# Moving the preparation and expert pieces of an attention pipeline to other steps, with the query and key projections in halves

**Profile.** One profiled execution on the slowest core, in us unless ns is written; L12 is line 12 of the kernel. 1 busy time (PEld: TensorE's weight loads), 2 busy tenths in 40 slices (PEclk: granted clock), 3 DMA queues, 4 the chain that ended last, 5 costly groups with the idle time before them and its releaser, 6 DMA issues. The chain is left out here.

```text
span 516.3 us, 9625 instructions; the slowest of 8 cores (514.2 to 516.3 us)
## 1 busy us (share of the span) xinstructions
PE 466.7 (90%) x3066; PEld 147.8 (29%) x3066; DVE 436.9 (85%) x612; ACT 353.2 (68%) x737; POOL 197.6 (38%) x384
## 2 busy tenths in 40 slices
PE   7789989998999999999999999999999766998975
PEld 3122222232232232223222221222234631212533
DVE  5699998999899889889988998999995538884486
ACT  3028888788888878888888888788875121878321
POOL 5836233624644172355318334712135142111123
PEclk9799999999999999999999999999999989799999
DMA  1423311032012103201420311031000014000000
GB/s 41 97 56 113 80 39 32 8 85 64 6 43 75 43 3 90 50 22 29 109 63 3 87 44 32 23 79 38 4 13 1 1 28 96 3 2 3 1 1 20
DMA packets 25921, 20.99 MB, mean 41 GB/s; under 512 B 8392, under 2 KB 23440, under 8 KB 25872
## 3 DMA queue, kind: packets, MB, share of 16 engines
q1 hardware_dynamic: 24912, 19.59, 15.7%
q10 hardware_dynamic: 960, 0.79, 0.7%
HBM read 4.43 MB, written 0.26 MB: 9 GB/s over the span
## 5 line engine op out<-in xcount | busy, mean ns | idle before, releaser
L1501 DVE TENSOR_REDUCE negmax<-ps_s 128x2 f32<-128x1024 f32 x288 | 339.5, 1212 | 27.0 <-PE ps_s L1252 25.6
L1060 ACT ACTIVATE prob<-ps_ring 128x512 f32<-128x512 f32 x576 | 306.9, 604 | 58.4 <-PE ps_ring L1256 52.9
L1256 PE MATMUL ps_ring<-qkx 64*128 64x512 bf16 x576 | 185.6, 387 | 18.2 <-DVE negmax L1501 11.9
L1274 PE MATMUL ps_pv<-prob,vx 128*32 128x512 f32 (+1 forms) x1256 | 156.6, 575 | 1.0 <-ACT prob L1060 0.9
L1260 PE MATMUL ps_s<-qkx 64*128 64x512 bf16 x288 | 113.0, 392 | 6.5 <-DMA qkx<-parts 4.0
L1252 PE MATMUL ps_s<-qkx 64*128 64x512 bf16 x288 | 110.3, 383 | 0.0
L1256 PEld LDWEIGHTS ps_ring<-qkx 64*128 64x128 bf16 x576 | 41.8, 93 | 194.1 <-DVE negmax L1501 80.3
L687 POOL TENSOR_TENSOR negparts<-negmax,one 128x16 bf16<-128x16 f32 (+1 forms) x40 | 8.5, 213 | 170.7 <-DVE negmax L1501 161.2
L1194 PE MATMUL ps_pv<-zeros,identb 128*128 128x512 bf16 x125 | 37.5, 426 | 9.7 <-POOL identb L893 2.6
L1070 ACT ACTIVATE negT<-ps_ring 64x128 bf16<-64x128 bf16 (+1 forms) x38 | 10.3, 271 | 43.5 <-PE ps_ring L1297 42.6
L1274 PEld LDWEIGHTS ps_pv<-prob,vx 128*32 128x32 f32 x1256 | 25.7, 109 | 42.2 <-issue 34.8
(11 more groups left out here) (269 smaller groups left out, 439.4 us busy)
## 6 DMA issues: line engine op xcount, KB each, us to landing
qkx<-parts SPq DMA_DIRECT2D x204, 64.0 KB, 2.0
x_before<-in_x SPq DMA_DIRECT2D x8, 256.0 KB, 3.0
qkx<-negT SPq DMA_DIRECT2D x72, 8.0 KB
w_sb<-in_w SPq DMA_DIRECT2D x2, 512.0 KB
qkx<-zeros SPq DMA_DIRECT2D x28, 32.0 KB, 1.9
qkx<-parts ACTq DMA_DIRECT2D x12, 64.0 KB, 2.2
raw<-in_wd SPq DMA_DIRECT2D x1, 176.0 KB, 3.7
bqk<-in_bk SPq DMA_DIRECT2D x8, 0.1 KB
```

Source lines behind the costliest of these rows:

```text
L1060: sc.activation(prob[:, b % P_RING, hh, :], ps_side[bank], ACT.Exp).then_inc(copied[bank], 1)
L1256: te.matmul(ps_side[bank], kx[slot][rows, h2, P * kt:P * (kt + 1)], qx[slot][rows, h2, :], start=True, stop=True).then_inc(filled[bank], 1)
L1274: last = te.matmul(ps_pv[SQUARE * hh:SQUARE * (hh + 1), cols], window(unit % 2, kt, HG * g + hh), prob[:, b % P_RING, hh, cols], start=(g ...
L1501: ve.tensor_reduce(negmax[:, unit % 2, u + 1 - PAIR:u + 1], ps_s[pair_place(unit, u)][:], X, ALU.max, negate=True).then_inc(max_done, 1)
```

**Timings so far.**

- time, median of 3: 517.88 us (517.69 to 519.83)
- the profiled execution: 518.05 us, span of its slowest core 516.3 us
- busy, share of the span: PE 90%, DVE 85%, ACT 68%, POOL 38%
- row maxima on DVE: 288 reductions of 1212 ns, 339.5 us busy, 27.0 us idle before them, 25.6 of it ended by PE's scores
- exponentials on ACT: 576 of 604 ns, 306.9 us busy, 58.4 us idle before them

**Task.**

```python
qkv = einsum('bnc,dc->bnd', layernorm(x), w_qkv)          # layer 0
q, k, v = split_heads(qkv)                                # 16 heads of 8
x = x + softmax(q * 8**-0.5 @ k.T) @ v @ w_proj.T + b_proj
x = x + moe(layernorm(x))       # 8 experts, one for each token, capacity 512, 128 -> 128 -> 128
x = x + attention(layernorm(x)) # layer 1, with biases
x = x + gated_ffn(layernorm(x)) # values and weights rounded to FP4 blocks
```

**Modification.** It moves pieces. The next unit's queries and keys are each computed and copied in two halves of 256 tokens: queries at steps -36 and -32 (before whole at -40), keys at -28 and -24 (before whole at -32). GpSimd's `qsplit` moves from -32 to -27 and `ksplit` from -24 to -22. The values move from -8 and -4, ahead of the unit, to its own steps 4 and 8. VectorE's `stats` and `ln` are set 4 steps apart instead of 2, and the expert pieces `h` go from steps 0, 8, 16, 40 and 52 of a unit to 0, 16, 24, 52 and 56. Amounts of arithmetic and the data moved stay as they were; there are two more matmuls and two more ACT copies a unit for the halves, in units 1 to 7.

```diff
--- before.py
+++ after.py
@@ -91,9 +91,9 @@
 
 
 PREPARE_BESIDE = [
-    (-74, ("load",)), (-60, ("stats", 0)), (-58, ("ln", 0)), (-44, ("xT", 0)), (-40, ("q",)),
-    (-32, ("qsplit",)), (-32, ("k",)), (-24, ("ksplit",)), (-14, ("xb",)), (-8, ("v", 0)),
-    (-4, ("v", 1)), (-11, ("rows", 0)), (-5, ("rows", 1)), (7, ("rows", 2)), (21, ("rows", 3)),
+    (-74, ("load",)), (-58, ("stats", 0)), (-54, ("ln", 0)), (-44, ("xT", 0)), (-36, ("q", 0)), (-32, ("q", 1)),
+    (-27, ("qsplit",)), (-28, ("k", 0)), (-24, ("k", 1)), (-22, ("ksplit",)), (-14, ("xb",)), (4, ("v", 0)),
+    (8, ("v", 1)), (-11, ("rows", 0)), (-5, ("rows", 1)), (7, ("rows", 2)), (21, ("rows", 3)),
 ]
 
 ROUTE = [(119, ("top",)), (121, ("equal",)), (123, ("rank",)), (125, ("argmax",)), (127, ("tally",))]
@@ -101,11 +101,11 @@
 ROUTE_OWN = [(116, ("stats", 2)), (118, ("ln", 2)), (128, ("xT", 2)), (132, ("logits",)), (135, ("top",)),
              (137, ("equal",)), (139, ("rank",)), (141, ("argmax",)), (143, ("tally",))]
 
-ROUTE_BESIDE = [(116, ("stats", 2)), (118, ("ln", 2))]
-
-EXPERTS = [(137, ("expl",)), (142, ("gate",)), (144, ("xg",)), (150, ("maskT",)), (164, ("xgT",))]
-HSTEP = ([2 * U + at for at in (40, 52)] + [n * U + at for n in (3, 4) for at in (0, 8, 16, 40, 52)]
-         + [5 * U + at for at in (0, 8, 16, 40)])
+ROUTE_BESIDE = [(118, ("stats", 2)), (122, ("ln", 2))]
+
+EXPERTS = [(137, ("expl",)), (142, ("gate",)), (144, ("xg",)), (150, ("maskT",)), (152, ("xgT",))]
+HSTEP = ([2 * U + at for at in (52, 56)] + [n * U + at for n in (3, 4) for at in (0, 16, 24, 52, 56)]
+         + [5 * U + at for at in (0, 16, 24, 52)])
 EXPERTS += [(at, ("h", n // 2, n % 2)) for n, at in enumerate(HSTEP)]
 
 YSTEP = {(t, a): tuple((LAST - 1) * U + at for at in (69, 75, 80, 85))[2 * t + a] if t < 2 else (LAST - 1) * U + (104, 118, 119, 197)[2 * t + a - 4]
@@ -153,7 +153,7 @@
 
 
 def halved(kind, unit):
-    return OWN < unit < LAST if kind == "v" else kind == "proj" and unit < LAST - 1
+    return OWN < unit < LAST if kind in ("q", "k", "v") else kind == "proj" and unit < LAST - 1
 
 
 def parts_of(kind, unit):
@@ -174,7 +174,7 @@
         return sorted([(-START[unit] - 32, ("load",)), (40, ("xbr",))] + ATTENTION + PROJECT_BESIDE + PREPARE_BESIDE[1:]
                       + ROUTE_BESIDE, key=lambda s: s[0])
 
-    late = {("stats", 0): -50, ("ln", 0): -47, ("xT", 0): -36, ("q",): -32, ("k",): -28, ("qsplit",): -28} if unit == OWN + 3 else {}
+    late = {("stats", 0): -50, ("ln", 0): -47, ("xT", 0): -38} if unit == OWN + 3 else {}
     beside = [(late.get(s[1], s[0]), s[1]) for s in PREPARE_BESIDE]
     return ((ATTENTION_LAST if unit == LAST else ATTENTION_RUN_OUT if unit == LAST - 1 else ATTENTION)
             + ([] if unit == LAST else PROJECT_BESIDE if halved("proj", unit) else PROJECT_LAST)
```

**After the run.** The edit cost 1.3% of the run time.

The changed kernel takes 525.91 us (525.39 to 526.81) against 518.37 us before: ratio 1.0133, 95% interval [1.0110, 1.0156]. It is some 7 us slower, outside the predicted range of 505.0 to 518.5 us. The profiled execution took 525.95 us; its slowest core is core 7 with a span of 523.3 us.

What follows compares the result with a forecast made beforehand. VectorE was taken to set the pace, only nearly, beside the experts; 4 us from the scaled-output wait plus 4 from score waits, less 2 for halves, made 6 us less: 512.0 us, between 505.0 and 518.5.

Steps and rivals of the forecast that it cites:

- The wait for the scaled output goes away, 4 of 5.7 us are gained: VectorE's five waits for the scaled output: query split moved behind the scaling on GpSimd takes back 4 of 5.7 us.
- The strongest way to a slower end: Late GpSimd splits stall TensorE's transpose at -13 some 1.5 us in seven units; with halves' 3 us, 522 us; slower 0.14.
- Pieces beside VectorE's small operations gain 4 to 5 of 14.7 us: VectorE's 37 score waits: extra TensorE and ScalarE pieces set around transposes, stats and ln give 4 to 5 us back.
- The halves cost 2 us: Query and key projections: two 0.431 us matmuls against 0.644 make 3 us on TensorE over seven units, 2 counted.

**Why the prediction was wrong.**

The forecast was 512.0 us, 6 us faster: 4 us from a VectorE wait that a reordering of GpSimd's work takes away, 4 us from TensorE's extra pieces placed beside VectorE's small operations, less 2 us for the halves. The kernel became some 7 us slower (525.91 against 518.37 us). The step that failed is the first: VectorE's wait was counted as time on the path.

**The main cause** is that VectorE's wait was not what set the time of a unit (one sequence's attention, 64 steps): GpSimd's queue stood behind it. In each unit GpSimd scales the output, splits queries and keys in three parts (for each of them four operations of 0.62 to 1.16 us), and splits the row maxima, one after the other; TensorE then transposes the parts of the row maxima, in order, ahead of the next scores. The change moved the split of the queries behind the scaling. That took 6.1 us out of five units (1 and 3 to 6) at VectorE's wait, and the queue behind it came no sooner: the split of the row maxima waited for the split of the keys, TensorE for the split of the row maxima, and VectorE for TensorE's scores. In the kernel before, that move alone made the time 0.52% longer (521.45 us), with 6.2 us of TensorE's waiting for the parts of the row maxima where there had been 0.4. On core 7 TensorE's transposition of those parts had started 36.29, 36.42 and 36.41 us after the first row maxima of units 1, 3 and 4; with the split moved alone it was 36.34, 36.63 and 36.50 us, although VectorE had been let go 1.24 us sooner. The same move with 0.9 us taken from each split brought 35.06, 35.81 and 35.67 us and made the kernel 1.2% faster (513.01 us), with no such wait left.

In the changed kernel a second limit stands beside that queue in the same half of a unit, the halves of queries and keys. Against the kernel before, the five units together took 2.6 us more as changed, 0.4 more with 0.9 us less in each split, 3.7 more with queries and keys whole, and 3.9 us less with both and the statistics and normalization put back. Neither limit alone sets the end; to remove one leaves the other.

The changed kernel's timeline shows the queue in unit 5, where TensorE's wait is longest (1.44 us; in units 1 to 4 and 6 it is 0.23), core 7:

```profile
287.00 1.17 POOL L697 TENSOR_TENSOR parts<-qk_rest,parts 128x512 bf16<-128x512 f32 x1 [0.16 <-issue]
...
288.12 0.22 POOL L687 TENSOR_TENSOR negparts<-negmax,one 128x16 bf16<-128x16 f32 x1
...
289.61 0.22 PE L1297 MATMUL ps_ring<-identb,negparts 128*128 128x128 bf16 x1 [1.44 <-POOL negparts L697]
...
290.40 1.23 DVE L1501 TENSOR_REDUCE negmax<-ps_s 128x2 f32<-128x1024 f32 x1 [1.83 <-PE ps_s L1252]
```

The last operation on the keys ends where the first on the row maxima starts; TensorE waits 1.44 us for the parts, VectorE 1.83 us for TensorE. In the kernel before, the row maxima were split right behind the keys in this unit as well, but TensorE came later and waited only 0.44 us:

```profile
281.60 1.16 POOL L697 TENSOR_TENSOR parts<-qk_rest,parts 128x512 bf16<-128x512 f32 x1 [0.16 <-issue]
...
282.72 0.22 POOL L687 TENSOR_TENSOR negparts<-negmax,one 128x16 bf16<-128x16 f32 x1
...
284.21 0.22 PE L1297 MATMUL ps_ring<-identb,negparts 128*128 128x128 bf16 x1 [0.44 <-POOL negparts L697]
```

The Trainium skill, "TensorE: Matmul & The Clock Gate", section "Architectural detail: the array is 16× 32×32, not 1× 128×128", says that GpSimd works strictly first in, first out, on each of its cores; the trace agrees, in that the split of the row maxima starts at 288.12 us, where the operation before it ends, to 0.05 us.

Point by point:

- *The wait for the scaled output goes away, 4 of 5.7 us are gained.* It went away wholly, 1.23 us in each of five units. That it would be gained is the step that failed: it was time on VectorE, but not on the path, which runs through GpSimd's queue, and the move alone made the kernel before 2.8 us slower (521.45 against 518.64 us). The row of the wait named GpSimd as the releaser; what else that queue had to release, 10 steps later, was priced only in the sentence on the other side, and with a low chance.
- *The strongest way to a slower end* was this mechanism: late splits, and TensorE standing at the transposition. It was put at 1.5 us in each of seven units and, with the halves, at 522 us (its own terms give some 523). The mechanism was right and its size was not: TensorE's wait there measured 3.0 us in six units, 1.4 of it in one. With the split moved alone it was 0.7 to 1.9 us in each of five units. That 522 us is near to the 525.91 measured is in part luck, since some 4.6 us of the loss lie in units 0, 2 and 7, for the most part by the new places of other pieces.
- *Pieces beside VectorE's small operations gain 4 to 5 of 14.7 us.* The waits for scores grew from 14.7 to 23.4 us. With the values put back ahead of their unit the kernel took 525.00 us, no clear difference, so no gain of their place beside the statistics is seen. For the experts' pieces the gain was not seen either, though no run isolates their new places in the changed kernel.
- *The halves cost 2 us.* A half's record took the 0.431 us counted, but each projection is two records that overlap: TensorE was at work 1.40 us for two halves and 1.12 us for a whole, 0.28 us more and not 0.22. With queries and keys whole again the kernel took 526.52 us, no less: 3.3 us came off steps 41 to 51 of the five units, and 5.1 us went on at steps 51 to 59, where TensorE waits for GpSimd. Their cost shows only once that queue is shorter: the five units then took 0.4 us more than before with the halves, and 3.9 us less without them and with the statistics and normalization put back (these two alone had brought 0.5 us).
- *Not in the prediction:* unit 0. There most reductions of the first half follow each other every 1.13 us, and the later normalization delayed the split of the row maxima behind it in GpSimd's queue. With statistics and normalization put back, unit 0 went from 44.9 to 41.8 us (before 42.7), and the time to 523.50 us, though the interval of its ratio, [1.0055, 1.0182], takes in the changed kernel's 1.0133.

GpSimd's queue, the later normalization and the halves together account for the sign: with whole projections, shorter splits and statistics and normalization put back, and all the other new places kept, the changed kernel took 515.89 us, 0.6% less than before (ratio 0.9937 [0.9913, 0.9961]). What stays open is the price of the other new places. Unit 2 is 1.5 us longer, 0.6 of it by the values; its gap at steps 27 to 29, behind the new step of `xgT` and beside a query half, grew by 1.35 us while that at the old step fell by 0.96, and in the kernel before, with the new places of the expert pieces and the second statistics alone, unit 2 stayed as long as it was. Unit 7 is 0.8 us longer, most of it gone with the values put back. And 2.2 us at steps 51 to 59 of the five units stay in the kernel with all three edits, about what the new places of the expert pieces and the second statistics alone added there in the kernel before (2.3 us).

**What to carry to other kernels.**

A wait that ends with a helper engine is that engine's queue seen from one side. Before a wait is counted as gain, list what stands behind it in the releaser's queue, how long it takes, and who waits for that next; here a mere change of order on that queue moved the wait, and with less work on it too the wait was gone (0.5% slower by order alone, 1.2% faster with 0.9 us less in each split as well). Whether the new order is still needed once the splits are shorter is not shown: shorter splits in the old order were not run. The Trainium skill, "Perfetto Trace Analysis", section "Optimization Strategy", advises to find the gaps of the engine that limits and to make what they wait for start sooner or end faster; here the scaled output did start sooner, and the kernel was slower (521.45 us) until the rest of GpSimd's queue was shortened as well (513.01 us). And GpSimd was busy only 38% of the span: what counted here was the length of its chain in the second half of a unit, with 4.0 us of operations in each of two splits.

**What had not been expected of the hardware.**

Starts of row maxima that wait for nothing are mostly 1.13 us apart, while the records of one last 1.21 us; the records overlap by 0.08 us. A gap is therefore to be read from starts, not from the ends of records; 288 records of 1.213 us are 349.3 us, where the page, which counts an overlap once, has 341.1.
